# Every block of probabilities turned through DRAM, with PV four steps behind the scores

### Which function is being tuned?

```python
h_q = (x @ w_q.T).reshape(b, lq, H, DH)          # x is normalised first
h_k = (key_value_states @ w_k.T).reshape(b, lk, H, DH)
h_v = (key_value_states @ w_v.T).reshape(b, lk, H, DH)
score = jnp.einsum('bqhd,bkhd->bhqk', h_q, h_k) + position_bias[None]
score = jnp.where(m, score, -jnp.inf)
score = jax.nn.softmax(score, axis=-1)
score = jnp.where(m, score, 0.0)
attn = jnp.einsum('bhqk,bkhd->bqhd', score, h_v).reshape(b, lq, H * DH)
out = attn @ w_out.T
return hidden_states + out
...
result = jnp.einsum('bsi,oi->bso', x, W) + b     # feed-forward part
combined = jnp.einsum('bse,bser,eor->bso', w, h, Bm) * SCALING
```

### What does the change do?

PV stands four steps behind the scores in place of three, and the output projection six in place of five. The transposes by TensorE and the copies that ScalarE made of them are gone: all 64 blocks are turned by VectorE and go through DRAM. The stores of even and odd blocks count on a semaphore each, and the load of a turned block is issued a step later than its stores, not in the same step. PV uses one PSUM bank for all blocks. VectorE makes C22 in the third step of each group, behind the maximum, in place of at the start of the fourth. The first two loads of keys stand ahead of the last spill of their unit. The order behind the loop is fitted to the longer distance.

```diff
@@ -31,10 +31,7 @@
 CHUNKS = 4
 PER_CHUNK = H // CHUNKS
 HEADS_HALF = PER_CHUNK // 2
-LAG = 3
-
-HEAD_TURNS = 3
-TAIL_TURNS = BLOCKS - 5
+LAG = 4
 
 
 
@@ -246,8 +243,7 @@
 
         bm_ready, scores_done, scores_read, max_done = sem("bm_ready"), sem("scores_done"), sem("scores_read"), sem("max_done")
         exp_done, inv_done, scale_done, probs_ready = sem("exp_done"), sem("inv_done"), sem("scale_done"), sem("probs_ready")
-        pt_done, pt_copied = sem("pt_done"), sem("pt_copied")
-        blocks_turned, blocks_out, probs_turned = sem("blocks_turned"), sem("blocks_out"), sems("probs_turned", 2)
+        blocks_turned, blocks_out, probs_turned = sem("blocks_turned"), sems("blocks_out", 2), sems("probs_turned", 2)
         pv_done, at_hi_done, at_lo_done = sem("pv_done"), sem("at_hi_done"), sem("at_lo_done")
         wo_hi_done, wo_lo_done, o_done, o_added = sem("wo_hi_done"), sem("wo_lo_done"), sem("o_done"), sem("o_added")
 
@@ -299,23 +295,9 @@
 
         LAST_EARLY = PREPARED[Q0 + 1]
 
-        def by_pe(s):
-            return s < HEAD_TURNS or s >= TAIL_TURNS
-
-        def pe_turns(s):
-
-            return s + 1 if s < HEAD_TURNS else HEAD_TURNS + s - TAIL_TURNS + 1
-
         def room_turns(s):
 
-            return (s - HEAD_TURNS - (s - HEAD_TURNS) % 2) // 2 + 1
-
-        def pv_bank(s):
-
-            return {1: ps_o[1], BLOCKS - 3: ps[3]}.get(s, ps_pv)
-
-        def turn_bank(s):
-            return ps_o[s % 2] if s < HEAD_TURNS else (ps[0], ps[2])[(s - TAIL_TURNS) % 2]
+            return s // 2 + 1
 
         block = ctx.enter_context(nc.Block())
 
@@ -430,15 +412,16 @@
                     sp.dma_start(resid[:, bs, :], x[bs].rearrange("b p d -> p b d")).then_inc(x_in[half], 16)
                 if n < Q0 - 1:
                     spill(n + 1, 0)
+                else:
+
+                    for cell in range(4):
+                        sp.wait_ge(spilled[0][cell], 16)
+                    sp.wait_ge(x_lo_done, 1)
+                    sp.wait_ge(x_summed, 1)
+                    load_k(0)
+                    load_k(1)
                 spill(n, 3)
 
-
-            for cell in range(4):
-                sp.wait_ge(spilled[0][cell], 16)
-            sp.wait_ge(x_lo_done, 1)
-            sp.wait_ge(x_summed, 1)
-            load_k(0)
-            load_k(1)
             sp.wait_ge(x_summed, 4)
             load_bias(0)
             load_bias(1)
@@ -458,21 +441,22 @@
 
             def store_blocks(s):
                 rows = turn_room[s % 2].rearrange("(k c) (q f) -> c k q f", c=SQUARE, f=P)
-                sp.wait_ge(blocks_turned, s - HEAD_TURNS + 1)
+                sp.wait_ge(blocks_turned, s + 1)
                 if room_turns(s) > 1:
                     sp.wait_ge(probs_turned[s % 2], 16 * (room_turns(s) - 1))
                 for q in range(P // SQUARE):
                     sp.dma_start(rows[:, :, q, :], blocks_t[SQUARE * q:SQUARE * (q + 1), s % 2, :].rearrange(
-                        "p (k f) -> p k f", f=P)).then_inc(blocks_out, 16)
+                        "p (k f) -> p k f", f=P)).then_inc(blocks_out[s % 2], 16)
 
             def load_turned(s):
-                sp.wait_ge(blocks_out, 64 * (s - HEAD_TURNS + 1))
-                sp.wait_ge(pv_done, s - 1)
+                sp.wait_ge(blocks_out[s % 2], 64 * room_turns(s))
+                if s >= 2:
+                    sp.wait_ge(pv_done, s - 1)
                 sp.dma_start(probs_t[:, s % 2, :], turn_room[s % 2]).then_inc(probs_turned[s % 2], 16)
 
             for s in range(BLOCKS):
                 g, j = s // NB, s % NB
-                if s > 0 and not by_pe(s - 1):
+                if s > 0:
                     store_blocks(s - 1)
                 if s + 4 < BLOCKS:
                     sp.wait_ge(scores_done, s + 1)
@@ -492,13 +476,16 @@
                     sp.dma_start(fk_raw, f_wk).then_inc(fka_in, 16)
                     sp.dma_start(fa_raw, f_a).then_inc(fka_in, 16)
                     sp.dma_start(bm_sb, f_bm).then_inc(bm_in, 16)
-                if LAG <= s < BLOCKS - 1:
-                    sp.wait_ge(pv_done, s - 2)
-                    load_v(s + 1)
-                if s > 0 and not by_pe(s - 1):
-                    load_turned(s - 1)
+                if s >= LAG:
+                    sp.wait_ge(pv_done, s - LAG + 1)
+                    load_v(s)
+                if s >= 2:
+                    load_turned(s - 2)
                 if j == 3 and LAST_EARLY + 3 + g < PAIRS:
                     load_kraw(LAST_EARLY + 3 + g)
+            load_turned(BLOCKS - 2)
+            store_blocks(BLOCKS - 1)
+            load_turned(BLOCKS - 1)
             for b in range(B - 1):
                 sp.wait_ge(result_done, b + 1)
                 sp.dma_start(out[b], resid[:, b, :]).then_inc(stored, 16)
@@ -744,7 +731,7 @@
                 act.wait_ge(pv_done, s + 1)
                 if s >= NB:
                     act.wait_ge(o_done, at_free(s))
-                copy(at_hi[:, head, TOK * half:TOK * (half + 1)], pv_bank(s)[:, :]).then_inc(at_hi_done, 1)
+                copy(at_hi[:, head, TOK * half:TOK * (half + 1)], ps_pv[:, :]).then_inc(at_hi_done, 1)
 
             def wo_high(g):
                 act.wait_ge(wo_in, 16 * (g + 1))
@@ -759,18 +746,10 @@
                                              bias=neg_max[:, s % 2, i:i + 1], accum_out=row_sum[:, s % 2, i:i + 1])
                 e.then_inc(exp_done, 1)
 
-            def probs_out(s):
-                act.wait_ge(pt_done, pe_turns(s))
-                if s >= 2:
-                    act.wait_ge(pv_done, s - 1)
-                copy(probs_t[:, s % 2, :], turn_bank(s)[:, :]).then_inc(pt_copied, 1)
-
             for s in range(BLOCKS):
                 g, j = s // NB, s % NB
                 n = Q0 + 1 + g
                 w = LAST_EARLY + 1 + g
-                if s - 2 >= TAIL_TURNS:
-                    probs_out(s - 2)
                 if w < PAIRS and j == 1:
                     raw_high(w)
                 if w < PAIRS and j == 2:
@@ -788,20 +767,13 @@
                     act.wait_ge(fka_in, 32)
                     copy(fka_hi[:, :, 0:E * DK], fk_raw)
                     copy(fka_hi[:, :, E * DK:KA], fa_raw).then_inc(fka_hi_done, 1)
-                if s == 2:
-                    probs_out(0)
                 if n < UNITS:
                     (t1_copy, u2_copy, u3_copy, c21_copy)[j](n)
-                if s in (3, 4):
-                    probs_out(s - 2)
                 if s >= LAG:
                     at_high(s - LAG)
                 exponentials(s)
-            probs_out(BLOCKS - 2)
-            at_high(BLOCKS - 3)
-            at_high(BLOCKS - 2)
-            probs_out(BLOCKS - 1)
-            at_high(BLOCKS - 1)
+            for s in range(BLOCKS - LAG, BLOCKS):
+                at_high(s)
 
             def yt_high(b):
                 act.wait_ge(yt_done, b + 1)
@@ -1068,7 +1040,7 @@
                 head, half = CELLS[s % NB]
                 ts = slice(TOK * half, TOK * (half + 1))
                 dve.wait_ge(at_hi_done, s + 1)
-                sub(at_lo[:, head, ts], pv_bank(s)[:, :], at_hi[:, head, ts]).then_inc(at_lo_done, 1)
+                sub(at_lo[:, head, ts], ps_pv[:, :], at_hi[:, head, ts]).then_inc(at_lo_done, 1)
 
             def wo_low(g, heads=slice(0, 2)):
                 dve.wait_ge(wo_hi_done, g + 1)
@@ -1079,8 +1051,8 @@
 
             def turn_blocks(s):
                 dve.wait_ge(probs_ready, s + 1)
-                if s >= HEAD_TURNS + 2:
-                    dve.wait_ge(blocks_out, 64 * (s - HEAD_TURNS - 1))
+                if s >= 2:
+                    dve.wait_ge(blocks_out[s % 2], 64 * (room_turns(s) - 1))
                 nc.vector.transpose(blocks_t[:, s % 2, :].rearrange("p (k b q) -> p k b q", k=P // SQUARE, b=HALF),
                                     probs[:, s % 2].rearrange("p b (k c) -> p k b c", c=SQUARE)).then_inc(blocks_turned, 1)
 
@@ -1092,20 +1064,18 @@
                     c12_sum(n - 1)
                 if j == 1 and n < UNITS:
                     c11_sum(n)
-                if j == 3 and n < UNITS:
-                    c22_sum(n)
                 if s >= LAG + 3:
                     add_output(s - LAG - 3)
                 dve.wait_ge(scores_done, s + 1)
                 dve.wait_ge(bm_ready, s + 1)
-                if s >= 2 and by_pe(s - 2):
-                    dve.wait_ge(pt_done, pe_turns(s - 2))
                 nc.vector.tensor_tensor(probs[:, s % 2], ps_s[s % 2][:, :].rearrange("p (b k) -> p b k", b=HALF),
                                         bias_mask[:, s % 2], ALU.add).then_inc(scores_read, 1)
                 dve.wait_ge(scores_read, s + 1)
                 nc.vector.tensor_reduce(neg_max[:, s % 2, :], probs[:, s % 2], AX_X, ALU.max,
                                         negate=True).then_inc(max_done, 1)
-                if s > 0 and not by_pe(s - 1):
+                if j == 2 and n < UNITS:
+                    c22_sum(n)
+                if s > 0:
```

(54 more changed lines are left out.)

### What did one profiled run look like?

The page is one execution under the profiler, slowest core; times in us unless marked ns, Lnnn a source line. Parts: engine busy times, 40 slices in busy tenths (PEclk is TensorE's granted clock), DMA queues, the critical chain, the costliest instruction groups (busy, mean ns, idle before and its releaser), DMA issues.

```text
span 828.1 us, 12660 instructions
## 1 busy us (share of the span) xinstructions
PE 822.5 (99%) x4222; PEld 700.9 (85%) x4222; DVE 586.8 (71%) x976; ACT 386.6 (47%) x957; POOL 261.6 (32%) x239
## 2 busy tenths in 40 slices
PE   9999999999999999999999999999999999999998
PEld 8888888888888888888888888888888888888897
DVE  6865835945757787777677767776777777788663
ACT  5643633532552465844444444454445444473221
POOL 0000000000000002955555555555555555362121
PEclk9999999999999999999999999999999999999999
DMA  8546537749976447476666666656665655750011
GB/s 310 187 158 201 177 144 216 210 147 184 228 260 193 145 166 248 130 221 186 208 204 182 187 207 205 186 182 207 205 187 182 206 180 162 258 163 1 14 39 51
DMA packets 122144, 147.53 MB, mean 178 GB/s; under 512 B 12640, under 2 KB 77024, under 8 KB 121824
## 3 DMA queue, kind: packets, MB, share of 16 engines
q1 hardware_dynamic: 122080, 146.72, 57.6%
HBM read 96.34 MB, written 50.34 MB: 177 GB/s over the span
## 4 chain that ended last, share of the span: by engine, by line
PE 99%; issue 0%; DVEq 0%; ACT 0%; DVE 0%
PE ps L1267 18%; PE ps L1268 18%; PE ps L1269 18%; PE ps L1409 7%; PE ps L1411 7%; PE ps L1410 7%; PE ps L1375 7%; PE ps L1320 7%; PE ps L1460 1%; PE ps L1458 1%; PE ps L1459 1%; PE ps L1505 1%; PE ps L1504 1%; PE ps L1503 1%; PE ps L1278 1%; PE ps L1277 1%
## 5 line engine op out<-in xcount | busy, mean ns | idle before, releaser
L607 ACT ACTIVATE part<-ps 128x512 f32<-128x512 f32 x138 | 82.5, 598 | 294.7 <-PE ps L1269 294.7
L515 POOL TENSOR_TENSOR probs<-probs,row_scale 128x512 f32<-128x512 f32 x64 | 67.5, 1055 | 183.0 <-DVE row_scale L1123 182.8
L515 POOL TENSOR_TENSOR bias_mask<-room,mask_neg 128x512 f32<-128x512 f32 x64 | 74.3, 1162 | 123.0 <-DMA room<-bias 123.0
L1409 PE MATMUL ps<-wo_hi,at_hi 128*128 128x512 f32 x256 | 102.5, 400 | 0.0
L758 ACT ACTIVATE probs<-probs,neg_max 128x128 f32<-128x128 f32 x256 | 99.2, 391 | 3.3 <-DVE neg_max L1106 3.2
L1411 PE MATMUL ps<-wo_hi,at_lo 128*128 128x512 f32 x256 | 100.2, 391 | 0.0
L1410 PE MATMUL ps<-wo_lo,at_hi 128*128 128x512 f32 x256 | 99.6, 389 | 0.0
L1065 DVE TENSOR_TENSOR resid<-ps,resid 128x512 f32<-128x512 f32 x128 | 85.1, 685 | 19.5 <-PE ps L1411 19.4
L1267 PE MATMUL ps<-wide_hi,kw_hi 128*128 128x512 f32 x224 | 96.5, 431 | 0.0
L1269 PE MATMUL ps<-wide_hi,kw_lo 128*128 128x512 f32 x224 | 87.9, 392 | 0.0
L1268 PE MATMUL ps<-wide_lo,kw_hi 128*128 128x512 f32 x224 | 87.5, 391 | 0.0
(11 more groups left out here) (134 smaller groups left out, 1697.8 us busy)
## 6 DMA issues: line engine op xcount, KB each, us to landing
k_room<-stage SPq DMA_DIRECT2D x64, 256.0 KB, 2.1
v_room<-stage SPq DMA_DIRECT2D x64, 256.0 KB, 2.6
room<-k_room SPq DMA_DIRECT2D x64, 256.0 KB, 2.8
room<-v_room SPq DMA_DIRECT2D x64, 256.0 KB, 3.5
kraw<-wqk SPq DMA_DIRECT2D x30, 512.0 KB, 4.9
turn_room<-blocks_t SPq DMA_DIRECT2D x224, 64.0 KB, 1.8
probs_t<-turn_room SPq DMA_DIRECT2D x56, 256.0 KB, 4.0
room<-wv SPq DMA_DIRECT2D x16, 512.0 KB, 6.2
```

The lines of the kernel that those rows point to most:

```text
L515: return nc.gpsimd.tensor_tensor(o, a, b, op)
L607: return nc.scalar.activation(o, i, ACT.Copy)
L1409: pe.matmul(ps_o[i][:, :], ah, wh, start=(h == 0), stop=False)
```

### How long did it take before?

| | before |
|---|---|
| median of three runs | 828.86 us (828.51 to 828.98) |
| the profiled execution | 829.91 us, span 828.1 us |
| TensorE busy | 822.5 us (99%) |
| VectorE busy | 586.8 us (71%) |
| ScalarE busy | 386.6 us (47%) |
| GpSimd busy | 261.6 us (32%) |
| scores of a block, start to the next product (719.70 to 720.51) | 0.81 us |
| a product, start to the next PV (720.51 to 721.97) | 1.46 us |
| PV of a block, start to the next product (721.97 to 722.78) | 0.81 us |
| four store issues of one block on SyncE (from 723.47) | 1.77 us |
| 32x32 turning of one block on VectorE | 0.70 us |

### Faster or slower?

The edit cost 5.9% of the run time.

| | before | changed |
|---|---|---|
| median | 828.92 us (828.51 to 830.32, six runs) | 877.97 us (873.36 to 881.84, six runs) |
| ratio | | 1.0586 (95%: 1.0566 to 1.0606) |
| the profiled execution | 829.91 us, span 828.1 | 873.36 us, span 871.6 |
| TensorE busy | 822.5 us | 832.8 us |
| TensorE not busy (span less busy) | 5.6 us | 38.8 us |

The change makes the kernel slower by 5.9%. The profiled execution is the fastest of the changed kernel's six, so its lines show the smaller part of the loss.

The account below looks back on a forecast made before the run. The prediction took TensorE, busy for 99% of the span, to set the time. Its terms, -3.4 - 0.2 + 2.8 + 1.0 + 0.4, summed to +0.6 us, so 829.4 us, range 826.3 to 832.2.

Parts of the forecast that it names:

- TensorE sets the time, so what leaves it counts in full, if nothing new makes it wait.: Whole kernel: TensorE, busy for 99% of the span, bounds the time; work removed from it is saved unless new waits arise.
- Eight blocks of transposes gone, -3.4 us.: On TensorE: 32 transposes for eight blocks leave, 8 x 0.43, about 3.4 us saved.
- C22 a step sooner, -0.2.: At the fourth block: making C22 a step sooner ends a short wait, perhaps 0.2 us saved.
- A wait of 2.8 us for block 0.: At the start: block 0's load, issued near 338.4, lands at 342.4; TensorE wants it at 339.6, so waits about 2.8 us.
- 1.0 us at the end for VectorE's additions, 0.4 where the last PV waits for a low half.: At the end: about 1.0 us of waits for additions, 0.4 for PV sharing one bank with the block before.
- The last block's own trip ends just before it is wanted.: At the end: the last block, turned near 749.5, is through DRAM near 757, just before it is wanted near 758.
- The sum, +0.6 us, 829.4.: Whole kernel: -3.4 - 0.2 + 2.8 + 1.0 + 0.4 = +0.6 us, so 829.4 us, within 0.2%.
- my range of 826 to 832: Whole kernel: time between 826.3 and 832.2 us; chances: faster 0.30, same 0.40, slower 0.30.
- 4.0 us as its price: Turned block's load from DRAM: 4.0 us to landing, used for block 0 and for the last block.

### Why was the prediction wrong?

**The main cause.** The changed kernel took 877.97 us against 828.92 because SyncE, which works its list in order, issues the load of turned block s-2 at the end of a step and the stores of block s at the start of the next, into the same one of the two slots in DRAM, so these stores wait until that load has landed. That closes a ring. In the means of blocks 8 to 59 it is 2.0 us for the four stores, 1.4 us for the two or three loads issued behind them, and 4.0 us from the issue of the turned load to its landing (mostly 3.1 to 4.8): 7.4 us, as measured for a block in the middle of the loop (7.44), where TensorE needs 6.95. TensorE then stands idle ahead of PV, the product of the turned probabilities with the values (33.3 us in all). Stores began 5.84 us behind the turning (median), 0.03 us before the change, and for 61 of 62 blocks within 0.1 us of that landing. With that one call moved ahead of the stores and all else of the change kept, the kernel took 829.79 us; with the order kept and four slots in place of two, 837.48 us.

**Step by step.**

- *"TensorE sets the time, so what leaves it counts in full, if nothing new makes it wait."* The condition is what failed. In the middle of the loop I costed nothing at all, since no work changes there. But the order on SyncE changes in every step. The prediction followed block 0 and the last block alone through the later load. The wait that it did not follow is the other one on the same slot: the next stores behind this load. It cost 25.9 us in blocks 8 to 60, and 16.4 more at the ends (blocks 0 to 8: 46.8 us against 40.6 with the call moved; 60 to 63: 24.1 against 13.9).
- *Eight blocks of transposes gone, -3.4 us.* Borne out: TensorE's busy time was 822.5 us before, and 818.7, 820.0 and 820.6 us in the three kernels that keep this work and have the ring open or short (four slots; the turned load ahead of the stores; the key and value loads behind it), so 1.9 to 3.8 us less.
- *C22 a step sooner, -0.2.* No run shows this term: TensorE waits for no C22 in the trace before. Its one wait in the fourth block there, 0.94 us ahead of PV, ended 0.1 us behind the landing of that block's turned load, and is gone with the call moved.
- *A wait of 2.8 us for block 0.* It was 1.43 us in the changed kernel: the load was issued at 337.62 and not at 338.4, since VectorE's maximum of block 2 came at 333.27 and not at 333.95, and it landed in 2.9 us and not in 4.0. What I had not seen is a second wait at block 2, 2.72 us, where the load stands behind stores that themselves stand late. With the load ahead of the stores neither is there, as block 0's landed at 338.13, 0.9 us before its PV; but PV of block 1 waits 1.50 us for the low half (the remainder of the split operand) of block 0, which is in no term.
- *1.0 us at the end for VectorE's additions, 0.4 where the last PV waits for a low half.* The first is of the size found where the ring is open: with the call moved, outputs waited 0.8 us for additions; in the changed kernel this is hidden behind larger waits. The last PV waited only 0.1 us; the 0.5 us for a low half fell on an output behind it, in the changed kernel as well.
- *The last block's own trip ends just before it is wanted.* Right in order, late in time: in the changed kernel it landed at 796.08 and its PV began at 798.83; with the call moved, at 751.96 and 755.06.
- *The sum, +0.6 us, 829.4.* With the call moved the kernel came to +0.2 us (829.79 against 829.62, not to be told from zero): TensorE gave back 2.5 us and idled 2.2 more. That the total comes so near is in part luck: the 2.8 us for block 0 are not there, and 1.5 us that were not forecast stand in their place. What puts the miss of 48 us on the ring is the one call moved, not this sum. The 3.4 us at stake were small beside what an order of issue can cost, and my range of 826 to 832 had no room for a case of this kind.

**The clock's share.** Against the kernel with the call moved, which has the same work for TensorE, the profiled span is 43.8 us longer: 31.0 are idle time (38.8 against 7.8), 12.8 are busy time (832.8 against 820.0). The latter goes with the granted clock, 0.988 in the mean against 1.000. From the table by stretches of the changed kernel (length; busy us of TensorE, weight loads, VectorE, ScalarE, GpSimd; granted clock, DMA share, GB/s):

```profile
346.00:350.00 4.00, 4.00 (x26) 3.61 (x27) 3.41 (x8) 3.33 (x11) 3.56 (x4) 1.00 0.81 242
350.00:354.00 4.00, 1.28 (x7) 0.83 (x6) 2.89 (x6) 1.54 (x2) 3.61 (x4) 0.96 0.67 252
354.00:356.00 2.00, 2.00 (x9) 1.85 (x9) 0.00 (x0) 0.57 (x2) 0.32 (x1) 0.50 0.45 102
356.00:358.00 2.00, 2.00 (x8) 1.59 (x7) 1.06 (x4) 2.00 (x10) 0.00 (x0) 0.73 0.23 49
358.00:360.00 2.00, 2.00 (x15) 1.78 (x14) 1.32 (x3) 0.51 (x1) 1.11 (x2) 1.00 0.84 229
```

Behind the wait of 2.72 us (ended at 353.50) TensorE gets 0.50 of its clock, the lower of its two levels, 1.2 GHz, and a PV takes 1.89 us where it takes 1.05 to 1.13 at full clock; the 0.73 is the mean of a stretch with both levels. The Trainium skill names the same two levels ("TensorE: Matmul & The Clock Gate", What's actually happening), and this stretch agrees. The clock is no cause of its own: its mean was 1.000 in the profiled executions of all three kernels that opened or shortened the ring. In three of the four executions with four slots it was 0.996. How much of the 12.8 us would have been spent as idle time at full clock is open, since the ring sets the pace either way.

**What else was ruled out.** PV four steps behind the scores, the turning of all blocks through DRAM and C22's new place are all kept in the kernel that took 829.79 us. Moving only the key, value, weight and bias loads out of the ring gave 832.05 us: the ring then takes 4.7 us (an estimate from 1.8 for the stores, 0.1 and a landing of 2.8), less than TensorE's 6.95. The later load put alone into the kernel before, where PV stands three steps behind the scores, took 893.41 us, but for another reason: with four slots it still took 891.79 us. There PV waits for the load over a ring of two blocks (15.7 us from one PV to the next but one). So at a distance of three the later load is too late for PV, at four it is early enough for PV and too late for the slot.

**What stays open.** The four-slot kernel is 7.7 us slower than the one with the call moved. Its profiled execution took 835.28 us and shows waits of PV of 1.79, 3.05, 3.19 and 0.40 us, where the turned load stands last in a step with other loads; TensorE idles 14.8 us there against 7.8, which is more than the 5.7 us between the two profiled executions. The other three took 837.05 to 838.56 us with a mean clock of 0.996, so a part of the 7.7 us goes with the clock. Neither part was tried by a run.

### What carries over to other kernels?

Where an engine issues DMAs in order into slots that are used again, write down for each slot not only when its load is needed but also what waits for that load to land, and how far down the same engine's list it stands. If the reuse comes next in the list, the landing time is in the step, and the step can be no shorter than the sum of issues and landing around that ring (here 7.44 us for a block against the 6.95 us that TensorE needs), however idle the engines look. A second number to look at in a trace is the delay from the producer's end to the store's start: here 0.03 us went with stores that only their producer held, 5.8 us with stores that a slot held.

The Trainium skill has the rule "Issue the DMA early, do compute, wait on its semaphore late" ("DMA: Bandwidth & Descriptors", Rules for kernel authors); the two runs with one call in two places, 878 and 830 us, agree with it, if the wait meant is that of the next user of the slot as well as that of the consumer. The Trainium skill also says that the same gap, repeating on the engine that should be saturated, can mean that SBUF or PSUM is short for the next tile ("Perfetto Trace Analysis", Optimization Strategy). The changed kernel has gaps that repeat, 22 idle times ahead of PV of up to 6.0 us named "issue"; what was short here were slots in DRAM, and a better order (829.79 us) did more than more slots (837.48 us).

### What did the runs show of the hardware?

- The same load of 256 KB from DRAM landed in 2.8 us (median) when it was issued ahead of the key and value loads of its step, and in 3.7 to 4.1 us when it was issued behind them; as the last behind five others it took 5.8 and 9.0 us in the four-slot kernel, 6.5 and 7.7 us in the changed one. The prediction had taken 4.0 us as its price wherever it stands.
- In the changed kernel TensorE's waits of 1.93, 2.71, 2.72 and 3.18 us (at 599, 687, 353 and 742 us) were each followed by about 3 us at 0.50 of the clock, one of 1.57 us (at 568) was not. In the profiled execution with four slots the mean clock stayed at 1.000 in spite of waits of 3.05 and 3.19 us, and in three other executions of that kernel it was 0.996. So a wait of 2 to 3 us can bring the lower level or not, and the same kernel can differ from one execution to the next.
